# Two staging tiles instead of four for the weight quantization, and the square of y moved from hook 1 to hook 5 of a stage

## The chip, the cores and the metric

The kernel runs on the 8 cores of one Trainium2 chip (two dies of four cores). All cores run the same program on their own data, without talking to each other. The time is that of the slowest core, in device microseconds; lower is better.

## What is computed

One layer: a layernorm, a recurrent attention with ternary weights, a mixture of eight experts, and a gate.

```python
xn = layernorm(x)                                   # x: (4, 4096, 1024) f32
# bitlinear(x, W): scale = mean|W| per row, w = clip(round(W/scale), -1, 1)*scale, x @ w.T
r, k, v = sigmoid(bitlinear(xn, Wr)), bitlinear(xn, Wk), bitlinear(xn, Wv)
scale = exp(positions * log(sigmoid(decay)))
state = cumsum(k * v / clip(scale, 1e-10), axis=1) * scale
s = bitlinear(rmsnorm(r * state, ln_w), Wo)
chosen = argmax(xn @ gate_w.T)                      # one of 8 experts
ffn = xn + expert_w[chosen] @ xn                    # written as a sum over all experts, one-hot
out = x + s * silu(ffn)
```

## The kernel before, in words

A core has one of the four sequences and one half of its 4096 positions: 2048 positions of its own (xmain) and the 2048 before them (xpre), which it needs only for the running sum. Both are worked through in eight stages of 256 positions. Engine names: PE is TensorE, ACT is ScalarE, DVE is VectorE, POOL is GpSimd, SP issues most loads.

The program is a list of operations in the order in which they are emitted. Each names its engine and the buffers that it reads and writes; every engine works off its own operations strictly in that order, and waits on semaphores for the writers and readers of its buffers on other engines.

**Opening and prefix.** `emit_quant_round(m, c)` quantizes one block of 128 rows of a weight matrix: SP loads it (L250) into a staging tile; ACT takes the absolute value with its sum (L257, into sA) and the sign (L264, into sB); POOL makes two thresholds; DVE compares and multiplies (L267, L271, into qwb); PE transposes it (L277) and DVE copies the result out (L290 or L292). `quantize_matrix` does eight such rounds. It is called for wk and wv where it is defined and for both again at the bottom, so that 32 rounds come before the first layernorm. There is one sA, sB, sC and qwb; the staging tiles are four, stageQ0, stageQ1, stageP0 and stageP1, used in turn by c % 4. Then come eight prefix stages (layernorm, transposes, projections with wk and wv, product and sum). Each ends with two more rounds (blocks 2*(st%4) and 2*(st%4)+1 of wr or wo), and with one expert's weights, which POOL loads, converts and writes back to memory (escr).

**Main stages.** In stage st PE runs the eight experts with the matmuls of L610, 32 per expert, into four banks (p4 to p7); DVE takes each bank out into moe (L621 for the first expert, L626 for the others). Two tiles ebuf hold the weights. The first two experts of a stage are those left in them; each other expert's 2 MB are loaded by POOL (L591) when PE has finished the expert two before. Between the experts stand hooks with the rest of the work, numbered by the expert that they precede (index 0 to 7):

- hook 1: `emit_y`: ACT takes the sigmoid of four banks (L567, into sD), DVE multiplies with sA into sB (L571) and with sC into ybf (L573), ACT squares ybf into y2g (L575). Then, in stages above 0, `emit_gpre` (two additions of the previous stage's moe and xn_tm into stageP0 and stageP1, DVE L679), and the loads of the next tile x.
- hook 2: `emit_ln_math` of the next tile: ACT sums (L339) and squares (L348, L353), both writing sA as their unused full output; DVE L357 makes the variance; ACT Ln and Exp; DVE L380, L384; ACT writes xn_tm (L388). Then `emit_scan_ue`: DVE L512 into sA, ACT exponential into sB (L517).
- hook 3: PE transposes xn_tm (L408), ACT copies it into xn_fm (L414), and the gate follows.
- hook 4: ACT's sigmoid of stageP (L692, L693), DVE's product into sB (L697).
- hook 5: projection with wk (L501), DVE L523, eight exponentials on ACT into sA (L531); then the previous stage's output (L704, L708, L712) and the load of x into stageQ (`emit_xt_load`).
- hook 6: projection with wv, DVE L549 and the scan L555, ACT copies the carry (L561). Hook 8: projection with wr.

At the end of a stage `emit_rms_wo_out` sums y2g over the features (PE L639, ACT L646, L650), and multiplies ybf with wo (PE L664, ACT L672). It is the only reader of y2g.

Of the kernel before, what the change touches and what calls it, by code (L numbers as in the profile page):

```python
# [9 lines left out]
AF = mybir.ActivationFunctionType  # L10
# [30 lines left out]
class Prog:  # L41
# [5 lines left out]
    def op(self, engine, fn, reads=(), writes=(), kind="comp", ndma=1):  # L47
        if kind == "dma":
            assert writes, "dma ops must name their destination buffer"
        deps = []  # L50
        for b in reads:
            w = self.writer.get(b)
            if w is not None:
                deps.append(w)
        for b in writes:
            deps.extend(self.readers.get(b, ()))
            w = self.writer.get(b)
            if w is not None:
                deps.append(w)
        seen = set()  # L60
        ud = []
        for d in deps:
            if id(d) not in seen:
                seen.add(id(d))
                ud.append(d)
        h = Op(engine, fn, ud, kind, ndma, len(self.ops))
        h.semkey = writes[0] if kind == "dma" else engine
        self.ops.append(h)
        for b in reads:
            self.readers.setdefault(b, []).append(h)  # L70
        for b in writes:
            self.writer[b] = h
            self.readers[b] = []
        return h
# [37 lines left out]
def build_nc(debug_taps=False):  # L112
# [21 lines left out]
    with ExitStack() as stack:  # L134
        def sb(name, shape, dt=F32):
            return stack.enter_context(nc.sbuf_tensor(name, shape, dt))
# [9 lines left out]
        ybf = sb("ybf", [128, NCH * ST], BF16)  # L146
        y2g = sb("y2g", [128, NCH * ST], BF16)
# [6 lines left out]
        stageQ = [sb(f"stageQ{i}", [128, D]) for i in range(2)]  # L154
        stageP = [sb(f"stageP{i}", [128, D]) for i in range(2)]
# [49 lines left out]
        op = P.op  # L205

        def tap(name, ap, readkeys):
# [16 lines left out]
           writes=["gwsf"], kind="dma", ndma=NCH)  # L224
# [9 lines left out]
           reads=["decs"], writes=["sgd"])  # L234
        op("vector", lambda e: [e.tensor_scalar(dmx[:], sgd[:], 1e-7, None, ALU.max)],
           reads=["sgd"], writes=["dmx"])
        op("scalar", lambda e: [e.activation(Lc[:], dmx[:], AF.Ln)],
           reads=["dmx"], writes=["Lc"])
        op("vector", lambda e: [e.tensor_scalar(nLc[:], Lc[:], -1.0, None, ALU.mult)],
           reads=["Lc"], writes=["nLc"])  # L240
# [3 lines left out]

        def emit_quant_round(m, c):
            wTm = wT[m]
            sg = (stageQ + stageP)[c % 4]
            skey = ("stageQ0", "stageQ1", "stageP0", "stageP1")[c % 4]
            op("sync", lambda e, m=m, c=c, sg=sg: [
                e.dma_start(sg[:], w_h[m][c * 128:(c + 1) * 128, :])],  # L250
                writes=[skey], kind="dma")
            qta = sA[:, 0:D]
            qtb = sB[:, 0:D]
            qwq = sC[:, 0:D]
            qwbf = qwb[:]
            op("scalar", lambda e, sg=sg, qta=qta: [
                e.activation(qta, sg[:], AF.Abs, accum_out=qa[:, 0:1])],  # L257
               reads=[skey], writes=["sA", "qa"])
            op("gpsimd", lambda e: [
                e.tensor_scalar(qs[:], qa[:], 1.0 / D, _eps, ALU.mult, ALU.max),  # L260
                e.tensor_scalar(qsh[:], qa[:], 0.5 / D, 0.5 * _eps, ALU.mult, ALU.max)],
               reads=["qa"], writes=["qs", "qsh"])
            op("scalar", lambda e, sg=sg, qtb=qtb: [
                e.activation(qtb, sg[:], AF.Sign)],  # L264
               reads=[skey], writes=["sB"])
            op("vector", lambda e, qwq=qwq, qta=qta: [
                e.tensor_scalar(qwq, qta, qsh[:, 0:1], qs[:, 0:1],  # L267
                                ALU.is_ge, ALU.mult)],
               reads=["sA", "qsh", "qs"], writes=["sC"])
            op("vector", lambda e, qwbf=qwbf, qwq=qwq, qtb=qtb: [  # L270
                e.tensor_tensor(qwbf, qwq, qtb, ALU.mult)],  # L271
               reads=["sC", "sB"], writes=["qwb"])
            for q in range(2):
                bank = pb[q]

                def trq(e, q=q, bank=bank, qwbf=qwbf):
                    return [e.matmul(bank[:, i2 * 128:(i2 + 1) * 128],  # L277
                                     qwbf[:, (4 * q + i2) * 128:(4 * q + i2 + 1) * 128],
                                     ident[:], start=True, stop=True)
                            for i2 in range(4)]  # L280
                op("tensor", trq, reads=["qwb", "ident"], writes=[f"p{q}"])

                def evq(e, q=q, bank=bank, m=m, c=c, wTm=wTm):
                    ins = []
                    for i2 in range(4):
                        kc = 4 * q + i2
                        dst = wTm[:, kc * D + c * 128: kc * D + (c + 1) * 128]
                        src = bank[:, i2 * 128:(i2 + 1) * 128]
                        if m == "wo":
                            ins.append(e.tensor_scalar(dst, src, lnw[:, kc:kc + 1], None, ALU.mult))  # L290
                        else:
                            ins.append(e.tensor_copy(dst, src))  # L292
                    return ins
                op("vector", evq, reads=[f"p{q}", "lnw"], writes=[m + "T"])

        def quantize_matrix(m):
            for c in range(8):
                emit_quant_round(m, c)
# [266 lines left out]
        def emit_y(rb0=4):  # L565
            op("scalar", lambda e, rb0=rb0: [
                e.activation(sD[:, 2 * i * ST:(2 * i + 2) * ST],  # L567
                             pb[rb0 + i][:, 0:512], AF.Sigmoid)
                for i in range(4)],
                reads=[f"p{rb0 + i}" for i in range(4)], writes=["sD"])  # L570
            op("vector", lambda e: [e.tensor_tensor(sB[:], sD[:], sA[:], ALU.mult)],  # L571
               reads=["sD", "sA"], writes=["sB"])
            op("vector", lambda e: [e.tensor_tensor(ybf[:], sC[:], sB[:], ALU.mult)],  # L573
               reads=["sC", "sB"], writes=["ybf"])
            op("scalar", lambda e: [e.activation(y2g[:], ybf[:], AF.Square)],  # L575
               reads=["ybf"], writes=["y2g"])

        esched = []
        for _p in range(NST):
# [96 lines left out]
        def emit_gpre(st, pp):  # L676
            for j in range(NSUB):
                op("vector", lambda e, j=j, pp=pp: [
                    e.tensor_tensor(stageP[j][:], moe[0][:, j * D:(j + 1) * D],  # L679
                                    xn_tm[pp][:, j * D:(j + 1) * D], ALU.add)],  # L680
                    reads=["moe0", f"xn_tm{pp}"], writes=[f"stageP{j}"])

        def emit_xt_load(st):
            def ldxt(e, st=st):
                return [e.dma_start(stageQ[j][:],
                                    xmain_h[st * ST + j * 128: st * ST + (j + 1) * 128, :])
                        for j in range(NSUB)]
            op("sync", ldxt, writes=["stageQ0", "stageQ1"], kind="dma", ndma=NSUB)
# [35 lines left out]
        for st in range(NST):  # L724
# [15 lines left out]
            reads=["tcols"], writes=["tc2"])  # L740
        op("vector", lambda e: [
            e.tensor_tensor(tcols[:, 0:16], tc2[:, 0:16], tc2[:, 16:32], ALU.add)],
            reads=["tc2"], writes=["tcols"])
        op("vector", lambda e: [
            e.tensor_tensor(carry[:], tcols[:, 0:8], tcols[:, 8:16], ALU.add)],
            reads=["tcols"], writes=["carry"])
# [4 lines left out]
        def front_A(st):  # L751
            pp = st % 2
            emit_transposes(pp)
            emit_gate(pp)
# [21 lines left out]
        def mk_hooks(st):  # L776
            pp0 = (st - 1) % 2

            def h1():
                emit_y(rb0=0)  # L780
                if st > 0:
                    emit_gpre(st - 1, pp0)
                if st + 1 < NST:
                    emit_ln_load(st + 1, (st + 1) % 2, xmain_h, prefix=False)

            def h2():
                if st + 1 < NST:
                    emit_ln_math(st + 1, (st + 1) % 2, xmain_h, prefix=False)
                    emit_scan_ue(st + 1, (st + 1) % 2)

            def h3():
                if st + 1 < NST:
                    front_A(st + 1)

            def h4():
                if st > 0:
                    emit_tail2a(st - 1, pp0)

            def h5():
                if st + 1 < NST:  # L800
                    front_B(st + 1)
                if st > 0:
                    emit_tail2b(st - 1, pp0)
                emit_xt_load(st)

            def h6():
                if st + 1 < NST:
                    front_C(st + 1)

            def h8():  # L810
                if st + 1 < NST:
                    front_D(st + 1)
            return {1: h1, 2: h2, 3: h3, 4: h4, 5: h5, 6: h6, 8: h8}
# [93 lines left out]
```

How the kernel before makes its waits and increments, by code:

```python
    def emit(self, eng_name, eng, sems):  # L91
        last = {}
        for h in self.ops:
            if h.engine != eng_name:
                continue
            for d in h.deps:
                if (h.engine == "tensor" and d.engine == "tensor"
                        and d.kind != "dma"):
                    continue
                if not d.awaited or d.cnt <= last.get(d.semkey, 0):
                    continue
                eng.wait_ge(sems[d.semkey], d.cnt)
                last[d.semkey] = d.cnt
            insts = h.fn(eng)
            if h.kind == "dma":
                for i in insts:
                    i.then_inc(sems[h.semkey], 16)
            elif h.awaited:
                insts[-1].then_inc(sems[h.engine], 1)
# [717 lines left out]
        @block.sync  # L827
        def _(sync):
            P.emit("sync", sync, sems)
            sync.wait_ge(sems["outhbm"], P.totals["outhbm"])
            if debug_taps and "taphbm" in sems:
                sync.wait_ge(sems["taphbm"], P.totals["taphbm"])
```

## Time and profile before

| what | value |
|---|---|
| three runs | 1269.89, 1271.43, 1271.35 us, median 1271.35 |
| profiled execution | 1266.76 us |
| spans of its cores | 1255.3 to 1264.8 us |
| busy share on the page | PE 72%, DVE 55%, ACT 36%, POOL 7% |
| DMA | 196.23 MB, mean 155 GB/s |
| opening and prefix | up to about 483 us; then eight stages of 95 to 98 us |

A busy share is an average over parts that are bound by different engines. In the opening, which the slices of 1 to 5 on the page show, PE is nearly idle; in the main stages it is busy nearly throughout. A row of the timeline gives the start in us, the duration in us, engine, line, operation, the tile written and the tiles read, how many instructions were merged, and in brackets the idle time of the engine before it and what ended it.

### The profile page before, as it was taken

Reading aid. Unit: us, or ns where it says so; the run is one execution under the profiler, and the core shown is the slowest. Engines: PE = TensorE matmul, PEld = TensorE weight load, DVE = VectorE, ACT = ScalarE, POOL = GpSimd, SP = SyncE. Lnnn points to the kernel's source line nnn. Section 1 sums busy time; section 2 is a strip of 40 time slices with the busy share of each in tenths; the row PEclk is TensorE's granted clock in tenths of the full one; section 3 lists DMA queues with packets and bytes.
Section 4 is the critical chain, followed back from the end, with each engine's and each line's share of the span. In section 5 each row is a group of like instructions: output and inputs, shape, how many; then the busy total and the mean of one; then the engine's idle time right before and its main releaser. Section 6 shows DMA issues by size and latency. Waiting matters only on the chain.

```text
span 1264.0 us, 17334 instructions; the slowest of 8 cores (1255.3 to 1264.8 us)
## 1 busy us (share of the span) xinstructions
PE 906.7 (72%) x5698; PEld 553.1 (44%) x5760; DVE 691.2 (55%) x1381; ACT 453.0 (36%) x929; POOL 86.5 (7%) x220
## 2 busy tenths in 40 slices
PE   1121236666566658899898999899899899799874
PEld 0111125455444544454454555455365365365331
DVE  4777755656665335454473473473563573563543
ACT  4444443333323254404603703703802812712102
POOL 0000001111111100000000000000000000000000
PEclk9999997777777779899899999899899999899887
DMA  4333526888768663513462662561470670470670
GB/s 136 112 105 117 175 71 134 207 198 207 196 169 203 139 149 134 200 67 125 174 206 73 232 200 75 204 225 67 169 257 34 230 249 27 178 254 12 224 242 33
DMA packets 37672, 196.23 MB, mean 155 GB/s; under 512 B 5840, under 2 KB 7888, under 8 KB 30416
## 3 DMA queue, kind: packets, MB, share of 16 engines
q0 software_dynamic: 17280, 134.23, 34.5%
q1 hardware_dynamic: 20304, 60.91, 15.0%
q8 instruction: 46, 0.75, 0.2%
q14 instruction: 42, 0.34, 0.1%
HBM read 186.73 MB, written 25.17 MB: 168 GB/s over the span
## 4 chain that ended last, share of the span: by engine, by line
PE 57%; DVE 25%; ACT 8%; issue 7%; DMA 2%; DVEq 1%; SPq 0%; ACTq 0%; POOL 0%; POOLq 0%
PE pb L610 24%; PE pb L501 24%; DVE qwb L271 5%; PE pb L664 4%; DVE sC L267 3%; DVE sC L555 2%; PE pb L277 2%; DVE wvT L292 2%; DVE wkT L292 2%; ACT xn_fm L414 2%; DVE sD L539 2%; DVE sD L549 2%; ACT sA L348 1%; PE pb L408 1%; ACT xn_tm L388 1%
## 5 line engine op out<-in xcount | busy, mean ns | idle before, releaser
L610 PE MATMUL pb<-ebuf,xn_fm 128*128 128x512 bf16 x1994 | 462.5, 391 | 47.0 <-DVE moe L626 30.9
L610 PEld LDWEIGHTS pb<-ebuf,xn_fm 128*128 128x128 bf16 x2048 | 203.6, 100 | 299.2 <-issue 78.1
L626 DVE SCALAR_TENSOR_TENSOR moe<-pb,ohb,moe 128x512 bf16<-128x512 f32 x224 | 167.8, 749 | 72.6 <-PE pb L610 57.9
L277 PE MATMUL pb<-identb,qwb 128*128 128x128 bf16 x384 | 48.5, 306 | 211.5 <-DVE qwb L271 211.5
L501 PE MATMUL pb<-xn_fm,wkT 128*128 128x256 bf16 x1024 | 134.3, 300 | 7.0 <-ACT xn_fm L414 7.0
L277 PEld LDWEIGHTS pb<-identb,qwb 128*128 128x128 bf16 x384 | 37.1, 137 | 222.8 <-issue 222.8
L501 PEld LDWEIGHTS pb<-xn_fm,wkT 128*128 128x128 bf16 x1024 | 109.0, 107 | 32.3 <-issue 8.9
L501 PE MATMUL pb<-xn_fm,wvT 128*128 128x256 bf16 x1024 | 114.4, 273 | 2.7 <-DVE sC L523 2.7
L501 PEld LDWEIGHTS pb<-xn_fm,wvT 128*128 128x128 bf16 x1024 | 100.1, 98 | 16.0 <-issue 3.0
L561 ACT COPY carryb<-sC 128x1 f32<-128x1 f32 x64 | 6.7, 187 | 216.5 <-DVE sC L555 216.5
L523 DVE SCALAR_TENSOR_TENSOR sC<-sB,pb 128x512 f32<-128x512 f32 x64 | 39.7, 682 | 80.5 <-PE pb L501 80.5
L591 POOL DMA_DIRECT2D ebuf<-escr x48 | 25.8, 537 | 734.5 <-PE pb L610 710.4
L408 PE MATMUL pb<-identb,xn_tm 128*128 128x128 bf16 x256 | 30.9, 276 | 56.4 <-ACT xn_fm L414 19.0
L621 DVE TENSOR_SCALAR moe<-pb,ohb 128x512 bf16<-128x512 f32 x32 | 24.0, 751 | 82.2 <-PE pb L610 82.2
L271 DVE TENSOR_TENSOR qwb<-sC,sB 128x1024 bf16<-128x1024 f32 x48 | 58.8, 1226 | 8.3 <-DVE sC L267 8.3
L501 PE MATMUL pb<-xn_fm,wrT 128*128 128x256 bf16 x512 | 57.2, 273 | 2.8 <-DVE sD L549 2.8
L517 ACT ACTIVATE sB<-sA 128x2048 f32<-128x2048 f32 x16 | 30.4, 1902 | 75.8 <-DVE sA L512 75.8
L414 ACT CAST xn_fm<-pb 128x512 bf16<-128x512 f32 x64 | 37.4, 584 | 55.8 <-PE pb L408 53.1
L664 PE MATMUL pb<-woT,ybf 128*128 128x512 bf16 x248 | 56.5, 387 | 0.6
L501 PEld LDWEIGHTS pb<-xn_fm,wrT 128*128 128x128 bf16 x512 | 50.0, 98 | 10.3 <-issue 3.1
L408 PEld LDWEIGHTS pb<-identb,xn_tm 128*128 128x128 bf16 x256 | 20.5, 119 | 68.3 <-issue 67.5
L257 ACT ACTIVATE sA<-stageP 128x1024 f32<-128x1024 f32 x24 | 25.4, 1057 | 53.4 <-DVE sC L267 53.0
(104 smaller groups left out, 894.6 us busy)
## 6 DMA issues: line engine op xcount, KB each, us to landing
ebuf<-escr POOLq DMA_DIRECT2D x48, 2048.0 KB, 9.3
ebuf<-ewt POOLq DMA_DIRECT2D x64, 256.0 KB, 9.3
escr<-ebuf POOLq DMA_DIRECT2D x8, 2048.0 KB, 9.2
xb<-xpre SPq DMA_DIRECT2D x16, 512.0 KB, 5.5
xb<-xmain SPq DMA_DIRECT2D x16, 512.0 KB, 11.9
stageQ<-xmain SPq DMA_DIRECT2D x16, 512.0 KB, 10.4
out<-s_sb SPq DMA_DIRECT2D x16, 512.0 KB, 5.0
stageQ<-wk SPq DMA_DIRECT2D x8, 512.0 KB, 3.8
```

The source lines that it names most:

```text
L267: e.tensor_scalar(qwq, qta, qsh[:, 0:1], qs[:, 0:1], ALU.is_ge, ALU.mult)],
L271: e.tensor_tensor(qwbf, qwq, qtb, ALU.mult)],
L277: return [e.matmul(bank[:, i2 * 128:(i2 + 1) * 128], qwbf[:, (4 * q + i2) * 128:(4 * q + i2 + 1) * 128], ident[:], start=True, stop=True) ...
L292: ins.append(e.tensor_copy(dst, src))
L408: ins.append(e.matmul(bank[:, u2 * 128:(u2 + 1) * 128], xnt[:, j * D + c * 128: j * D + (c + 1) * 128], ident[:], start=True, stop=True))
L414: e.copy(xnf[:, (2 * g) * ST:(2 * g + 2) * ST], bank[:, 0:512])],
L501: ins.append(e.matmul(bank[:, (ce % 2) * ST:(ce % 2) * ST + ST], wT[m][:, kc * D + ce * 128: kc * D + (ce + 1) * 128], xnf[:, kc * ST:(kc ...
L517: op("scalar", lambda e: [e.activation(sB[:], sA[:], AF.Exp)], reads=["sA"], writes=["sB"])
L523: e.scalar_tensor_tensor(sC[:, 2 * i * ST:(2 * i + 2) * ST], sB[:, 2 * i * ST:(2 * i + 2) * ST], CLIP_INV, pb[kb0 + i][:, 0:512], ALU.min, ...
L610: ins.append(e.matmul(bank[:, 0:512], xnf[:, kc * ST + j * 128: kc * ST + (j + 1) * 128], kbuf[:, kc * D + nh * 512: kc * D + nh * 512 + 512],
L626: e.scalar_tensor_tensor(dst, bank[:, 0:512], ohcol, src2, ALU.mult, ALU.add)],
L664: ins.append(e.matmul(bank[:, 0:512], ybf[:, kc * ST + j * 128: kc * ST + (j + 1) * 128], wT["wo"][:, kc * D + nh * 512: kc * D + nh * 512 ...
```

## The change

Two edits. In `emit_quant_round` the staging tile is chosen among two instead of four, stageQ0 and stageQ1. The operation that squares ybf into y2g is taken out of `emit_y` (hook 1) and emitted as the last operation of hook 5. No operation is added or dropped.

```diff
         def emit_quant_round(m, c):
             wTm = wT[m]
-            sg = (stageQ + stageP)[c % 4]
-            skey = ("stageQ0", "stageQ1", "stageP0", "stageP1")[c % 4]
+            sg = stageQ[c % 2]
+            skey = f"stageQ{c % 2}"
@@ emit_y
             op("vector", lambda e: [e.tensor_tensor(ybf[:], sC[:], sB[:], ALU.mult)],
                reads=["sC", "sB"], writes=["ybf"])
-            op("scalar", lambda e: [e.activation(y2g[:], ybf[:], AF.Square)],
-               reads=["ybf"], writes=["y2g"])
@@ h5
                 if st > 0:
                     emit_tail2b(st - 1, pp0)
                 emit_xt_load(st)
+                op("scalar", lambda e: [e.activation(y2g[:], ybf[:], AF.Square)],
+                   reads=["ybf"], writes=["y2g"])
```

## Rows read from the trace of the kernel before

**Rows 1.** List of cores: span and mean granted clock.

```profile
core 0: 1263.1 us, clock 0.916
...
core 4: 1255.3 us, clock 0.916
core 5: 1264.8 us, clock 0.916
```

**Rows 2.** Waits, core 5: engine, line, releaser: total us, times, longest.

```profile
ACT y2g L575 <- DVE ybf L573: 67.2, 8, 9.1
...
PE pb L610 <- DMA ebuf<-escr: 22.6, 7, 4.3
...
PE pb L408 <- ACT xn_tm L388: 15.0, 5, 7.1
```

**Rows 3.** Timeline, core 5, main stage 1.

```profile
587.88 2.28 DVE L571 TENSOR_TENSOR sB<-sD,sA 128x2048 f32<-128x2048 f32 x1
...
592.65 1.91 ACT L575 ACTIVATE y2g<-ybf 128x2048 bf16<-128x2048 bf16 x1 [8.31 <-DVE ybf L573]
594.47 1.04 ACT L339 ACTIVATE sA<-xb 128x1024 f32<-128x1024 f32 x1
...
594.94 3.32 DVE L626 SCALAR_TENSOR_TENSOR moe<-pb,ohb,moe 128x512 bf16<-128x512 f32 x4
...
596.19 7.07 PE L610 MATMUL pb<-ebuf,xn_fm 128*128 128x512 bf16 x32 [2.25 <-DMA ebuf<-escr]
...
599.60 0.35 DVE L357 SCALAR_TENSOR_TENSOR nvar<-mcol,s2c 128x1 f32<-128x1 f32 x2 [1.35 <-ACT s2c L353]
...
604.89 1.89 ACT L517 ACTIVATE sB<-sA 128x2048 f32<-128x2048 f32 x1
...
605.13 0.61 PE L408 MATMUL pb<-identb,xn_tm 128*128 128x128 bf16 x8 [1.87 <-ACT xn_tm L388]
606.69 1.91 ACT L414 CAST xn_fm<-pb 128x512 bf16<-128x512 f32 x3
...
609.96 16.36 PE L610 MATMUL pb<-ebuf,xn_fm 128*128 128x512 bf16 x64
```

**Rows 4.** Timeline, core 5, ACT behind hook 5 of stage 1.

```profile
655.24 0.84 ACT L561 COPY carryb<-sC 128x1 f32<-128x1 f32 x8 [29.12 <-DVE sC L555]
```

**Rows 5.** Windows, core 5: length, busy by engine (instructions), granted clock, DMA.

```profile
core 5: us, PE busy (x) PEld busy (x) DVE busy (x) ACT busy (x) POOL busy (x), PEclk, DMA share, GB/s
...
603.30:609.90 6.60, 1.94 (x30) 1.44 (x31) 4.25 (x10) 5.71 (x7) 0.90 (x1) 0.86 0.68 243
609.90:626.30 16.40, 16.40 (x74) 7.05 (x72) 8.29 (x15) 13.03 (x35) 0.53 (x1) 0.85 0.35 105
...
704.80:708.30 3.50, 1.65 (x33) 1.22 (x31) 0.77 (x2) 2.34 (x4) 0.53 (x1) 1.00 0.21 56
708.30:723.00 14.70, 14.10 (x71) 6.31 (x68) 6.83 (x13) 11.53 (x32) 0.53 (x1) 1.00 0.66 221
```

**Rows 6.** Waits, core 5, stage 0 (481 to 515 us).

```profile
DVE nvar L357 <- ACT s2c L353: 3.8, 1, 3.8
...
PE pb L408 <- ACT xn_tm L388: 2.1, 1, 2.1
```

**Rows 7.** Waits of core 0 (first row); timeline of core 7, stage 3.

```profile
PE pb L408 <- ACT xn_tm L388: 11.9, 4, 7.1
```

```profile
799.08 0.61 PE L408 MATMUL pb<-identb,xn_tm 128*128 128x128 bf16 x8 [0.85 <-ACT xn_tm L388]
...
803.79 15.42 PE L610 MATMUL pb<-ebuf,xn_fm 128*128 128x512 bf16 x64
```

**Rows 8.** Opening, core 5: timeline of ACT; last, time to landing of L250's loads.

```profile
12.96 1.06 ACT L257 ACTIVATE sA<-stageQ 128x1024 f32<-128x1024 f32 x1 [1.75 <-DMA stageQ<-wk]
...
22.24 1.06 ACT L264 ACTIVATE sB<-stageP 128x1024 f32<-128x1024 f32 x1 [0.20 <-DVE qwb L271]
...
30.55 1.06 ACT L257 ACTIVATE sA<-stageQ 128x1024 f32<-128x1024 f32 x1 [2.43 <-DVE sC L267]
...
DMA to landing us min/median/max: 3.4/3.5/4.0
```

## Prediction

> **What bounds the kernel now.** I read five views, in this order. The list of cores first: the run lasted 1266.76 us with a slowest core of 1264.8 us, so about 2 us lie outside the span, and core 0 is only 1.7 us shorter, core 4 9.5 us [rows 1]. A gain on core 5 alone would therefore be cut off at core 0, and both have to be worked out. The median of the runs shown, 1271.35 us, is 4.6 us above the profiled execution; I make the sum on the profiled one and take its difference over.
>
> Second, the list of waits, for the instruction that is moved. ScalarE (ACT) sits idle 67.2 us in 8 waits in front of the square at L575, until VectorE (DVE) has written ybf [rows 2]. TensorE (PE) waits at L408, the transposes of the next tile, for xn_tm from ACT, 15.0 us in 5 waits. One of them, 7.1 us, lies before the first expert; the other four make 7.9 us, about 2 us each, at the third hook of a stage.
>
> Third, the timeline of one such stage, stage 1 on core 5 [rows 3]. It shows a chain: DVE writes sB (L571) and ybf (L573), ACT squares ybf (L575, 1.91 us) and only then begins the layernorm of the next tile (L339 at 594.47); DVE waits 1.35 us at L357 for its sums; PE, done with the third expert (expert index 2) at 596.19 + 7.07 = 603.26, waits 1.87 us for xn_tm. So the square, needed only at the stage's end, stands in the chain on which PE waits.
>
 In stage 2 the gap is 3.50 us, the clock in it and behind it is 1.00, and the same matmuls fit into 14.70 us instead of 16.40 [rows 5]. The wait has a follow-up cost. Fifth, the timeline of the opening with the time that its loads take to land [rows 8]: each round is paced by DVE and ACT, and loads are early except for the first.
>
> **Edit 1, the square goes to hook 5.** Removed from its old place: 8 times 1.91 us of ACT and the wait for ybf ahead of it.
>
> Where ACT can start. L339 writes sA, which L571 reads, so it can't start before 587.88 + 2.28 = 590.16. It began at 594.47, so the head start is at most 4.3 us. It is not all usable: L357 stands in DVE's queue behind L573, the two additions of L679 and the four evictions that begin at 594.94 and take 3.32 us, hence until 598.26. L357 ran at 599.60. The gain is 599.60 - 598.3 = 1.3 us; another 3 us of head start turn into ACT idle time. From L357 on all of the chain keeps its distances, so L408 moves from 605.13 to 603.8, still 0.5 us behind PE's 603.26.
>
> What lies behind L408. The first copy L414 runs behind L517 (1.89 us) at 606.69, and the experts begin at 609.96, 4.83 us after L408. In this kind of stage all of it moves together: 1.3 us.
>
> The clock. Core 7 has a stage in which PE waited 0.85 us instead of 1.87; its 64 matmuls took 15.42 us, against 16.36 on core 5 [rows 3, 7]. A wait that shrinks to 0.5 us should buy that too: 0.9 us. Bounds: nothing, and 16.40 - 14.70 = 1.7 us as in stage 2. So 1.3 + 0.9 = 2.2 us in such a stage. The Trainium skill ("TensorE: Matmul & The Clock Gate", Part 1) says that the slow clock is the default and that activity releases it; by this rule a smaller gap can only help, and if it removed the drop entirely the sum per stage would be 1.3 + 1.7 = 3.0 us. The trace agrees in direction, 0.85 behind the long gap and 1.00 behind the short one.
>
> Stage 0 is different, since there is no L679 ahead of L357: DVE waited 3.8 us for ACT there [rows 6]. The head start is then used nearly whole (3.8 us), the wait of 2.1 us at L408 goes, and L517 is over before the transposes, so that the stretch from the transposes to the experts shrinks from 4.83 us towards the 3.50 us of stage 2 [rows 5]: 1.2 us more. Together 3.3 us, with nothing taken for the clock.
>
> Other stages. In front of the third expert PE waits for its weights 22.6 us in 7 waits on core 5, up to 4.3 us [rows 2]. Where that wait is long, in stages 2, 3 and 5, xn_tm is ready before PE: nothing there. Stage 7 has no next tile: nothing.
>
> The sum. Core 5 has stage 0 and three stages like stage 1: 3.3 + 3 x 2.2 = 9.9 us. Core 0 waits for xn_tm 11.9 us in 4 waits, of which 7.1 before the first expert [rows 7]; 4.8 us remain in 3 waits, which fit two of 2.1 us and a small one (which gives its wait and the earlier L414, about 1.3 us as well): 2 x 2.2 + 1.3 = 5.7 us.
>
> The new place. At hook 5 the square stands behind the eight exponentials of L531 and ahead of L561, in front of which ACT idles 29.12 us [rows 4]. 1.91 us fit: cost nothing. PE needs y2g only behind the last projection. If this cover were gone, the square would push L561 by 1.91 us, which only the next scan reads. A reload of the activation table would cost under 3 us and lie in the same idle time.
>
> **Edit 2, two staging tiles instead of four in the quantization.** The load of row block c now waits for the Sign (L264) of block c-2 instead of c-4. On core 5 the Sign of block 2 ran from 22.24 to 23.30; block 4 was read at 30.55 [rows 8]. The new load of block 4 thus has 7.2 us, and the loads of the opening landed after 3.5 us in the median, 4.0 us at most. 3.2 us of room at the least: cost nothing; the cover is the DVE work of two rounds. If it were gone, each of 30 rounds would pay the excess. In the prefix phase the distance becomes one whole stage instead of two, and the x loads queued on SP behind such a load move later with it, still most of a stage ahead of their reader: nothing.
>
> At the very start two loads compete instead of four. ACT waited 1.75 us for the first one [rows 8]. The gain lies between 0 and 1.75 us; I take 1.0, since half the bytes are gone and other waits are close behind. Everything in the opening hangs on this first block, so it goes through to the end.
>
> **Together:** core 5: 1264.8 - 9.9 - 1.0 = 1253.9; core 0: 1263.1 - 5.7 - 1.0 = 1256.4. Core 0 sets the end: 8.4 us less than 1264.8. Against the median: 1271.35 - 8.4 = 1263.0 us.
>
> **Rivals.**
>
> *A, the forecast.* 1263.0, chance 0.60. Own range 1258.5 to 1266.5.
>
> *B, the clock gives nothing back*, and core 0's stages get only their 1.3 us each: 3 x 1.3 + 0 from the start = 3.9 us, that is 1263.1 - 3.9 = 1259.2; core 5: 1264.8 - 3.3 - 3.9 = 1257.6. Gain 5.6 us: 1265.8. For it: the remaining gap, 0.5 + 4.8 us, is still longer than the 3.5 us of stage 2. Against it: core 7's stage. 0.17.
>
> *C, more than forecast.* The drop of the clock goes too (1.7 instead of 0.9), or the distribution of late weights over the cores is kinder to core 0: gain 12 to 16 us, 1257. For it: before, the cores differ by 9.5 us for reasons that no edit touches. 0.09.
>
> *D, the stall moves to the transfer of expert weights.* Those 22.6 us [rows 2] have one place now. If the fourth and fifth expert, reached sooner, find their weights not landed, little is left: within 2 us of before, about 1270.5. For it: the third expert's weights came up to 4.3 us after 7.07 us of matmuls, 11.4 us after their load was due. The fifth's load is due when PE has finished the third; in a stage like stage 1 it now has 0.5 + 4.83 + 7.07 = 12.4 us, in stage 0 3.5 + 7.07 = 10.6 us, 0.8 too few at worst. Against it: that is 0.8 us once and not 8; all 7 waits of this kind are those in front of the third expert. 0.10. The case that ACT's layernorm waits for something else than the square, so that the edit does nothing, is in here; [rows 3] show ACT going from the square straight to L339, with no wait for x.
>
> *E, the opposite sign: the two staging tiles are too few.* It decides at a landing over 7.2 us. Were the usual landing 9 us, 1.8 us would be missing in each of 30 rounds: 54 us, less 8.4: about 1317. For it: a first read that waits 1.75 us for its load. Against: between 20 and 140 us the loads landed after 3.4 to 4.0 us [rows 8]. 0.04. The Trainium skill ("Perfetto Trace Analysis", Optimization Strategy) says that a bubble which repeats can mean too few buffers for the next tile; it is the rule that speaks against this edit, and no such bubble is in the trace of before.
>
> **How the numbers follow.** The likeliest is A: 1263.0. What a measurement can tell from no change is about 0.2%, 2.5 us. Faster (below 1268.8): A, B and C, 0.86. Same: nearly all of D, 0.09. Slower: E and a rest of D, 0.05. The range takes in A, B, half of C and the near part of D: 1256.5 to 1269.
>
> **What the profile after would show.** ACT: L339 right behind the end of L571, ahead of the end of L573; idle time between L353 and L363 in its place; the square at hook 5 without a wait and without a reload. DVE: no wait of note at L357. PE: the waits for xn_tm at or under 0.6 us, 64 matmuls in about 15.4 us behind them. L257: no wait for stageQ beyond the first two rounds, a first read before 12.96. Wrong would be the forecast if L339 starts later than 1 us behind L571, if the gap's follow-up cost stays at 16.4 us, if L257 waits in every round, or if the slowest core is one whose stages were set by late weights throughout.

## The result, and the profile after

| what | before | after |
|---|---|---|
| median | 1269.49 us (10 runs) | 1254.11 us (10 runs) |
| ratio after/before | | 0.9892, interval 0.9866 to 0.9918 |
| profiled execution | 1266.76 us | 1254.32 us |
| mean of the eight cores' spans, over the executions | 1260.1 us | 1247.8 us |

Some executions of any kernel here are slowed by a lower clock on one die or both; they are in the medians, but not in the ratios and not in the row of means. The ratio is a gain of 13.7 us (10.4 to 17.0). The forecast was 8.4 us, a ratio of 0.993, which lies outside the interval, and 1254.11 us lies below the lower end of the range, 1256.5. The direction was right, the size was not. Of the 8.9 us between 1263.0 and 1254.1, 1.9 are the median of before, which came out lower with more runs; the other 7.0 are what these two medians gain beyond the forecast (15.4 instead of 8.4); by the ratio it is 5.3.

The list of cores of after, to be read against [rows 1]:

```profile
core 0: 1244.3 us, clock 0.921
...
core 3: 1252.8 us, clock 0.918
core 4: 1246.7 us, clock 0.922
core 5: 1251.8 us, clock 0.922
```

Core 0, which was to end last, ends 8.5 us ahead of core 3. The waits of core 3, the slowest (total us, times, longest):

```profile
ACT sA L339 <- DVE sB L571: 42.2, 7, 6.7
...
DVE nvar L357 <- ACT s2c L353: 29.1, 8, 5.5
...
ACT L363 <- DVE nvar L357: 20.7, 7, 3.6
PE pb L608 <- DMA ebuf<-escr: 12.2, 5, 2.7
...
PE pb L408 <- ACT xn_tm L388: 8.5, 5, 7.1
```

Against [rows 2]: ACT's 67.2 us of idle time have moved from the square to L339 (42.2) and L363 (20.7). The 29.1 us of DVE at L357 all lie in the prefix; in the main stages it waited 11.5 us for ACT there before, and no longer does. Behind the first 7.1 us the waits for xn_tm have gone from 8.0 to 1.4 us on this core, and from 7.9 to 4.1 us on core 5. The waits with DMA as their releaser are halved (22.6 to 12.2), but the list names only the last releaser: in stages 1 to 6 PE idles 3.1 us ahead of the third expert before and 2.4 us after, as a mean of all cores, and 1.9 us of it is a wait for DVE's evictions, which stays when the load is left out (before_no3rd, below). The timeline of core 3, stage 1, beside [rows 3]; the experts' matmuls are L608 now, their evictions L624, the additions of `emit_gpre` L677:

```profile
585.89 2.28 DVE L571 TENSOR_TENSOR sB<-sD,sA 128x2048 f32<-128x2048 f32 x1
...
588.27 1.06 ACT L339 ACTIVATE sA<-xb 128x1024 f32<-128x1024 f32 x1 [5.91 <-DVE sB L571]
588.28 2.29 DVE L573 TENSOR_TENSOR ybf<-sC,sB 128x2048 bf16<-128x2048 f32 x1
...
590.49 2.35 DVE L677 TENSOR_TENSOR stageP<-moe,xn_tm 128x1024 f32<-128x1024 bf16 x2
...
593.02 0.30 ACT L353 ACTIVATE s2c<-sq 128x1 f32<-128x1 f32 x2
593.30 3.31 DVE L624 SCALAR_TENSOR_TENSOR moe<-pb,ohb,moe 128x512 bf16<-128x512 f32 x4 [0.46 <-DVE stageP L677]
...
594.45 7.07 PE L608 MATMUL pb<-ebuf,xn_fm 128*128 128x512 bf16 x32 [2.50 <-DMA ebuf<-escr]
...
596.53 0.34 DVE L357 SCALAR_TENSOR_TENSOR nvar<-mcol,s2c 128x1 f32<-128x1 f32 x2
...
596.94 1.28 ACT L363 ACT_TABLE_LOAD   x1 [3.62 <-DVE nvar L357]
...
601.83 1.89 ACT L517 ACTIVATE sB<-sA 128x2048 f32<-128x2048 f32 x1
602.06 0.61 PE L408 MATMUL pb<-identb,xn_tm 128*128 128x128 bf16 x8 [0.54 <-ACT xn_tm L388]
...
603.63 2.58 ACT L414 CAST xn_fm<-pb 128x512 bf16<-128x512 f32 x4
...
606.76 15.63 PE L608 MATMUL pb<-ebuf,xn_fm 128*128 128x512 bf16 x64
```

L339 starts 0.10 us behind the end of L571 and beside L573. ACT has its sums at 593.32, but DVE reaches L357 only behind the four evictions, at 596.53, and with no wait. PE waits 0.54 us for xn_tm. Each of these was forecast for such a stage; over all cores the waits for xn_tm are 0 to 1.04 us, 0.6 at most was forecast. The gap behind it lasts 602.06 to 606.76, 4.70 us. The windows of the gap and of the 64 matmuls, core 3, same columns as [rows 5]:

```profile
601.50:606.70 5.20, 1.74 (x31) 1.32 (x31) 2.97 (x5) 4.45 (x6) 0.53 (x1) 1.00 0.49 173
606.70:622.40 15.70, 15.70 (x74) 6.88 (x72) 7.44 (x14) 12.30 (x34) 0.53 (x1) 0.89 0.44 174
```

The granted clock behind the gap is 0.89, a little above the 0.85 of [rows 5]: part of this stretch still runs at 1.2 GHz. The new place of the square, and the first copy of the carry, on ACT of core 3:

```profile
619.88 3.31 ACT L531 ACTIVATE sA<-iot,Lc 128x256 f32<-128x256 f32 x8
623.10 1.89 ACT L803 ACTIVATE y2g<-ybf 128x2048 bf16<-128x2048 bf16 x1
...
651.30 0.85 ACT L561 COPY carryb<-sC 128x1 f32<-128x1 f32 x8 [26.31 <-DVE sC L555]
```

It runs with no wait and no table load, and ACT still idles 26.31 us ahead of L561 (core 5 before: 29.12). It is free. In the opening, every core waits once for a staging load, the first one, 0.4 to 2.4 us; here on core 3:

```profile
13.11 1.06 ACT L257 ACTIVATE sA<-stageQ 128x1024 f32<-128x1024 f32 x1 [2.20 <-DMA stageQ<-wk]
```

So nothing waits for a staging tile in later rounds. The second waits of cores 0, 5 and 7 before (2.3, 1.7 and 0.9 us) are gone, but the first read is no earlier: 12.2 to 13.3 us over the cores, 11.8 to 13.5 before, a mean of 12.8 in both.

**Where the time went.** From the timelines I took, on all eight cores of the profiled executions, the time from the first expert's matmul of a stage to that of the next. The main stages begin at 482.9 to 486.1 us, on average at 484.5 before and 484.3 after. Stage 7 ends with its last matmul. Means over the cores, in us:

| | stage 0 | stages 1 to 6, each | stage 7 |
|---|---|---|---|
| before | 96.54 | 96.79 | 82.6 |
| after | 92.75 | 95.59 | 81.0 |

That is 3.8 + 6 x 1.2 + 1.6 = 12.6 us, and nothing from the opening.

Before has two kinds of stage. In 19 of the 48 stages 1 to 6 the third expert's weights came early: PE waited about 2 us ahead of that expert and 2 us for xn_tm, and in most of them the 64 matmuls took 16.0 to 16.8 us, 97.7 to 98.3 us in all. In most of the others the third expert began 3.1 to 4.6 us late; there was no wait for xn_tm, the gap mostly lasted 3.6 to 4.3 us and the matmuls about 14 us: 95.3 to 96.8 us. (Five lie between, with 0.4 to 0.9 us of wait for xn_tm and 96.7 to 96.8 us.) The later weights go with the shorter stage. In after 42 of the 48 stages take 95.4 to 96.3 us; five have a wait above 3 us ahead of the third expert, and they take 95.0 us on average, the others 95.7. The experiments ask what made these kinds, and what each part of the change gave.

### The profile page after: what moved, and what is told of

The parts are those of the page before. It is cut to its first block, busy times and chain, and to the rows that moved or that the text cites. A ratio compares the mean times of both kernels' runs of the same rounds, so it can differ in the third digit from the quotient of the medians.

```text
span 1252.8 us, 17404 instructions; the slowest of 8 cores (1241.6 to 1252.8 us)
## 1 busy us (share of the span) xinstructions
PE 906.6 (72%) x5760; PEld 551.7 (44%) x5760; DVE 690.1 (55%) x1381; ACT 454.1 (36%) x929; POOL 86.0 (7%) x220
## 4 chain that ended last, share of the span: by engine, by line
PE 57%; DVE 25%; issue 7%; ACT 5%; DMA 5%; DVEq 1%; SPq 0%; POOL 0%; ACTq 0%; POOLq 0%
PE pb L608 25%; PE pb L501 23%; PE pb L662 5%; DVE qwb L271 5%; DVE sC L267 3%; DVE sC L555 2%; ACT xn_fm L414 2%; PE pb L277 2%; DVE wvT L292 2%; DVE wkT L292 2%; DMA ebuf<-ewt 2%; DVE sD L539 2%; DVE moe L624 2%; DVE sD L549 1%; DMA ebuf<-escr 1%
## 5 line engine op out<-in xcount | busy, mean ns | idle before, releaser
L608 PE MATMUL pb<-ebuf,xn_fm 128*128 128x512 bf16 x2048 | 465.4, 388 | 42.4 <-DVE moe L624 30.2
L608 PEld LDWEIGHTS pb<-ebuf,xn_fm 128*128 128x128 bf16 x2048 | 202.6, 100 | 295.1 <-issue 71.4
L624 DVE SCALAR_TENSOR_TENSOR moe<-pb,ohb,moe 128x512 bf16<-128x512 f32 x224 | 167.8, 749 | 69.7 <-PE pb L608 54.1
L257 ACT ACTIVATE sA<-stageQ 128x1024 f32<-128x1024 f32 x48 | 50.8, 1058 | 99.5 <-DVE sC L267 96.3
L561 ACT COPY carryb<-sC 128x1 f32<-128x1 f32 x64 | 6.8, 188 | 203.1 <-DVE sC L555 203.1
L408 PE MATMUL pb<-identb,xn_tm 128*128 128x128 bf16 x256 | 29.2, 265 | 49.0 <-ACT xn_fm L414 20.8
L517 ACT ACTIVATE sB<-sA 128x2048 f32<-128x2048 f32 x16 | 30.5, 1903 | 77.2 <-DVE sA L512 77.2
L264 ACT ACTIVATE sB<-stageQ 128x1024 f32<-128x1024 f32 x48 | 50.6, 1055 | 19.5 <-DVE sC L523 11.8
L414 ACT CAST xn_fm<-pb 128x512 bf16<-128x512 f32 x64 | 37.4, 584 | 55.6 <-PE pb L408 52.9
L501 PEld LDWEIGHTS pb<-xn_fm,wrT 128*128 128x128 bf16 x512 | 50.1, 98 | 10.3 <-issue 3.1
## 6 DMA issues: line engine op xcount, KB each, us to landing
ebuf<-ewt POOLq DMA_DIRECT2D x64, 256.0 KB, 15.2
xb<-xpre SPq DMA_DIRECT2D x16, 512.0 KB, 10.6
xb<-xmain SPq DMA_DIRECT2D x16, 512.0 KB, 12.3
```

Of the source, the lines that this page charges most:

```text
L414: e.copy(xnf[:, (2 * g) * ST:(2 * g + 2) * ST], bank[:, 0:512])],
L501: ins.append(e.matmul(bank[:, (ce % 2) * ST:(ce % 2) * ST + ST], wT[m][:, kc * D + ce * 128: kc * D + (ce + 1) * 128], xnf[:, kc * ST:(kc ...
L608: ins.append(e.matmul(bank[:, 0:512], xnf[:, kc * ST + j * 128: kc * ST + (j + 1) * 128], kbuf[:, kc * D + nh * 512: kc * D + nh * 512 + 512],
L624: e.scalar_tensor_tensor(dst, bank[:, 0:512], ohcol, src2, ALU.mult, ALU.add)],
```

## The experiments

Ratios are against the kernel before, in the same rounds on the same chip. "Stages" is the mean over the cores and over stages 1 to 6, in us.

### One part alone: sq_only and stage_only

sq_only has the square's move alone, stage_only the staging tiles alone.

```diff
@@ stage_only
-            sg = (stageQ + stageP)[c % 4]
-            skey = ("stageQ0", "stageQ1", "stageP0", "stageP1")[c % 4]
+            sg = stageQ[c % 2]
+            skey = f"stageQ{c % 2}"
```

> The kernel before with the first edit alone: the square moved to hook 5, four staging tiles kept. Theory 1 (the square carried the whole gain): the ratio of the changed kernel, 0.989, within 0.002, and stages 1 to 6 of 95.6 us on average. Rival (the staging tiles or the order of the x loads in the prefix carry part of it): a ratio of 0.992 or more, and the first expert starting later than in the changed kernel.

> The kernel before with the second edit alone: two staging tiles, the square at hook 1. Theory 1: no change, ratio 0.998 to 1.002, stages 1 to 6 of 96.8 us on average as before, no wait of ACT for stageQ after the first round. Rival: part of the gain, 0.994 to 0.997, out of the opening or out of the phase in which the cores start their first stage.

sq_only: 1254.75 us, 0.9898 [0.9871, 0.9926]; stages 95.57, stage 0 93.55. stage_only: 1266.73 us, 0.9991 [0.9977, 1.0005]; stages 96.79; L257 waits once for a load, up to 2.1 us. The square carries the whole change. The staging tiles give at most 0.2%, and the 1.0 us forecast for them can't be told from nothing.

### The wait or the work: sq_small

The square's old place still waits for ybf, but with an eighth of the work; the rest goes to hook 5.

```diff
-            op("scalar", lambda e: [e.activation(y2g[:], ybf[:], AF.Square)],
+            op("scalar", lambda e: [e.activation(y2g[:, 0:ST], ybf[:, 0:ST], AF.Square)],
                reads=["ybf"], writes=["y2g"])
@@ h5
                 emit_xt_load(st)
+                op("scalar", lambda e: [e.activation(y2g[:, ST:], ybf[:, ST:], AF.Square)],
+                   reads=["ybf"], writes=["y2g"])
```

> The kernel before with the square at hook 1 cut to an eighth of ybf (256 of 2048 columns), the other seven eighths at hook 5. The wait for ybf stays, the 1.9 us of the square shrink to about 0.4. Theory 1 (from stage 1 on only 1.3 us of the head start could be used, since DVE reaches L357 no sooner): ACT starts L339 about 2.8 us later than in the changed kernel and yet L357 runs as early, so stages 1 to 6 are 95.6 us as in the changed kernel; only stage 0 gains less, by about 2.4 us. Ratio 0.991. Rival (the start of ACT's layernorm is what counts): about a third of the gain, ratio 0.996.

1257.69 us, 0.9922 [0.9899, 0.9945]; stages 95.7, stage 0 95.64. Its timeline, core 5, stage 3:

```profile
780.32 2.28 DVE L571 TENSOR_TENSOR sB<-sD,sA 128x2048 f32<-128x2048 f32 x1
...
785.09 0.42 ACT L575 ACTIVATE y2g<-ybf 128x256 bf16<-128x256 bf16 x1 [8.31 <-DVE ybf L573]
785.41 1.04 ACT L339 ACTIVATE sA<-xb 128x1024 f32<-128x1024 f32 x1
...
790.60 0.34 DVE L357 SCALAR_TENSOR_TENSOR nvar<-mcol,s2c 128x1 f32<-128x1 f32 x2
...
796.80 0.61 PE L408 MATMUL pb<-identb,xn_tm 128*128 128x128 bf16 x8
```

ACT still waits for ybf and starts L339 5.1 us after L571 has begun, against 2.4 us in after, yet L357 waits for nothing, 10.3 us behind L571 (after: 10.6). From stage 1 on DVE's queue is the bound, so the 1.5 us of shorter square are enough and the head start beyond them is worth nothing, as forecast. In stage 0, where no additions and so no such bound exist, the head start counts: 95.64 here, 92.75 after. That is 2.9 of the 3.2 us between the two kernels' core means (1251.0 and 1247.8).

### Twice the cost: sq_double

The square is done twice at hook 1.

> The kernel before with the square at hook 1 done twice. Two theories on the stages in which the third expert's weights come late. Turns: the two cores of a pair take turns, the one that waits for weights is ready early for the next stage; a stage set by the layernorm chain gets 1.9 us longer plus some clock, the other kind has 2 us of slack and stays, so the average of stages 1 to 6 rises by about 1.2 us and stage 0 by 1.9 to 3: ratio 1.007 to 1.009. Rival (the late weights are a property of a core's place and time and the turns a coincidence): the wait of 4 us stays where it is on the same share of stages and the slowest core, which may have any mixture, moves by 7 x 1.9 = 13 us or more, ratio 1.011 or above.

1282.1 us, 1.0111 [1.0081, 1.0141]. Each of the 48 stages takes 98.9 to 99.4 us: 2.3 more than before for 1.9 us of work. The ratio is the rival's (1.011 or above), not that of the theory of turns (1.007 to 1.009), which had given the stages with late weights 2 us of slack. The two kinds of stage have become one: even where the third expert began 3.1 to 3.4 us late, PE now waits 1.1 to 1.3 us for xn_tm as well. A late load is thus no fixed reprieve; what slack it gave to the layernorm is used up. The rival's cause is not shown by that: as all stages are equally long, no pair of cores changes turns any more, and it is one core of a pair (3, 5 and 7) that has its weights 3 us or more late in nearly every stage.

### No late weights: before_no3rd and after_no3rd

The third expert's load is left out in stages 0 to 6 of before and of after. These two kernels compute that expert with weights that lie there already, and the output is another.

```diff
-            if not needs:
+            if not needs or (g % 8 == 2 and g < 56):
                 return
```

> The kernel before without the load of the third expert's weights in stages 0 to 6 (its matmuls run on what lies in the tile, so those weights are left out of the result). Theory of turns: the late weights were what made a stage short for the layernorm chain (95.3 to 96.8 us) and the other core's stage long (98 us). Without that load no stage has late weights, every stage is set by DVE's evictions and the layernorm chain, and all of stages 1 to 6 become 98 us: although a transfer of 2 MB and all waits of 2 to 4.5 us for it are gone, the stages get longer by 1.2 us each, the spans by about 7 us, less what the lighter traffic gives elsewhere. Rival (the wait for the weights costs what the list of waits says): stages with the 4 us wait lose 2 us of it and no other gets longer, stages 1 to 6 average 95 to 96 us, ratio 0.99.

> The changed kernel without the load of the third expert's weights in stages 0 to 6 (those weights are left out of the result). Theory of turns: in the changed kernel both kinds of stage take 95.3 to 95.9 us, so nothing in stages 1 to 6 changes by more than 0.5 us, and the third expert still starts 16 us after the stage, at DVE's evictions. Rival (transfers of expert weights set the stages of the changed kernel): 1 us or more per stage.

before_no3rd: 1271.42 us, **1.0039** [1.0024, 1.0055]; stages 97.63. It moves 14.7 MB less, has lost the waits for those loads, and is slower. What is left ahead of the third expert is 1.9 us in every stage 1 to 6, with DVE's evictions (L626) as the releaser: so much of the earlier waits was never the load's. after_no3rd: 1258.16 us, 0.9933 [0.9918, 0.9948]; stages 95.58, the same as after. Its ratio is 0.4% above that of after; its last stage, where the loads are as before, took 1.9 us longer in the profiled execution, which can be chance. Windows of before_no3rd, core 0, stage 2 (first three rows: third expert, gap, 64 matmuls) and stage 3 (gap, 64 matmuls):

```profile
696.00:703.20 7.20, 6.62 (x31) 2.83 (x29) 3.30 (x11) 5.95 (x16) 0.00 (x0) 1.00 0.74 257
703.20:709.90 6.70, 2.42 (x33) 1.73 (x34) 4.07 (x9) 5.71 (x8) 0.53 (x1) 0.67 0.82 267
709.90:725.10 15.20, 15.20 (x67) 6.75 (x66) 7.40 (x14) 12.05 (x33) 0.53 (x1) 0.92 0.40 134
799.90:806.60 6.70, 2.19 (x33) 1.61 (x34) 4.09 (x9) 5.73 (x8) 0.97 (x1) 0.84 0.70 221
806.60:822.90 16.30, 16.30 (x67) 7.00 (x66) 8.17 (x15) 12.87 (x34) 0.53 (x1) 0.86 0.43 144
```

Now every stage has the long gap: PE waits 2.2 us for xn_tm, and is busy 2.2 to 2.4 of 6.7 us. The clock falls in it or behind it, and the same 64 matmuls take 15.2 us when it recovers sooner and 16.3 when later; the pattern is alike on all cores, stage by stage (means 97.83, 96.72, 97.83, 98.55, 96.94, 97.89). This explains the kinds of before: a late load lets PE wait ahead of the third expert instead of behind it. In before (stages 1 and 2 of core 3, whose rows stand in the section on the prediction) that costs 1.9 us of wait and, at the lower clock, 8.75 instead of 7.07 us for the expert, and gives back 1.9 us at L408, 1.2 in the gap and 2.4 in the 64 matmuls: 3.6 paid, 5.5 saved, 1.9 us net, the difference of the two stages (97.8 and 95.9; over all stages the kinds differ by 1.3, below).

The pair also gives the clean price of the change where no weights are late: 97.63 - 95.58 = 2.05 us per stage. L408 comes 1.33 us earlier in the stage, the gap from L408 to the experts is 0.15 us shorter, the 64 matmuls take 15.48 instead of 16.05. The forecast was 1.3 + 0.9 = 2.2.

### Which core ends last: before_st7_free and after_st7_free

All weight loads of the last stage are left out, so that its experts are computed with the two that lie there; the output is another.

```diff
-            if not needs:
+            if not needs or g >= 56:
                 return
```

> The kernel before without the six loads of expert weights in stage 7 alone (left out of the result: its experts run on what lies in the tiles). Theory: the spans of the cores of one execution differ (1255 to 1265 us) mostly by stage 7, 77.5 us on one core of a pair and 84 to 86 on the other, since there the loads follow each other every 7 us and two cores compete. Without them stage 7 is 75 to 78 us on all cores, the cores' spans lie within 4 us of each other, and the slowest falls by 7 us, ratio 0.994. Rival (the spread comes from the stages before): the spread stays above 7 us.

> The changed kernel without the loads of expert weights in stage 7 alone (left out of the result). Theory: as above, all cores within 4 us, slowest 1246. The distance to the same edit on the kernel before is then the gain of stages 0 to 6 alone, undisturbed by stage 7: 3.8 + 6 x 1.2 = 11 us, and the same on every core within 2 us, which is what a sum by core (5.7 on one, 9.9 on another) did not say. Rival: the cores gain by different amounts, as they did in the sum.

before_st7_free: 1250.89 us, 0.9881 [0.9853, 0.9909]; the last stage takes 69.5 us on average instead of 82.6, where 75 to 78 was expected, and so twice the expected 7 us are gone. In the profiled execution the spans lie within 3.2 us instead of 9.5 (1245.2 to 1248.4), in the other three within 4.3 to 6.5 us. after_st7_free: 1243.96 us, 0.9821 [0.9798, 0.9844], spans 1234.0 to 1242.7. So before's differences between cores come mostly from the last stage, whose six loads set its time. The trace of before says it too: its stages 0 to 6 sum to 675.6 to 678.9 us on all cores, its stage 7 takes 77.5 to 86.2 us. What I expected of after_st7_free failed: 11 us gain and 4 us of spread were written down, 9.0 us (means of the cores, 1246.7 to 1237.7) and 8.7 us of spread came. Its stage 0 lasted 91.7 to 97.3 us: six cores waited 3.6 to 4.3 us for the third expert's weights there. Stages 1 to 6 were 95.7.

### Further: exp_late, one_quant, late_one_quant

exp_late is after with the exponential L517 emitted behind the transposes' copies, so that L414 needn't stand behind it (in [rows 3] it does). one_quant is after without the first of the two quantizations of wk and wv, whose results the second writes again: 16 of 32 rounds. late_one_quant has both.

```diff
@@ exp_late, h3
                 if st + 1 < NST:
-                    front_A(st + 1)
+                    emit_transposes((st + 1) % 2)
+                    emit_scan_exp()
+                    emit_gate((st + 1) % 2)
@@ one_quant
-        quantize_matrix("wk")
-        quantize_matrix("wv")
-
```

> The changed kernel with ACT's exponential L517 emitted behind the four copies of the transposes (hook 3, ahead of the gate) instead of ahead of them (end of hook 2). Theory: in the stretch from the transposes to the fourth expert (4.7 us) PE waits 1.7 us for the first copy because the 1.9 us exponential is ahead of it; the stretch falls to 3.6 us as in the stages where xn_tm was long ready, 1.1 us for each of 7 stages, plus up to 1 us of clock: 7 to 12 us less than the changed kernel. Rival: the fifth expert's weights become the bound (they landed up to 11.4 us after their load was due) and take back most of it: 0 to 3 us.

> The changed kernel with wk and wv quantized once instead of twice (16 rounds instead of 32). Each round takes 4.83 us, so 77 us less, and nothing else moves: the experts' stages stay at 95.6 us. With two staging tiles: no wait of ACT for a load after the first rounds. If the opening had hidden a load of the prefix, less than 75 us would go.

> The changed kernel with the exponential behind the copies and with one quantization instead of two: both experiments together. The exponential took 1.1 us off the mean of stages 1 to 6 but nothing off the slowest core; with the quantization 87 us went. Sum of both: ratio 0.930, between 0.926 and 0.932; a version with less variance between a pair's cores would come out lower.

exp_late: 1254.55 us, 0.9902 [0.9884, 0.9921], no better than after, where 7 to 12 us were expected, though the gap went from 4.7 to between 3.6 and 4.1 us, the stages from 95.6 to 94.5, and the mean of the cores from 1247.8 to 1241.9. The slowest core kept its time (1253.4 to 1252.5): on core 3, the slowest of the profiled execution, two stages took 97.3 and 97.7 us. The longer is its stage 3; first two rows of PE, then POOL's load of the last expert's weights with its time to landing, then DVE:

```profile
831.09 7.07 PE L612 MATMUL pb<-ebuf,xn_fm 128*128 128x512 bf16 x32
841.57 8.75 PE L612 MATMUL pb<-ebuf,xn_fm 128*128 128x512 bf16 x32 [3.41 <-DVE moe L628]
...
824.87 0.53 POOL L593 DMA_DIRECT2D ebuf<-escr  x1 [13.37 <-PE pb L612]
DMA to landing us min/median/max: 11.0/11.0/11.0
...
828.57 1.23 DVE L710 TENSOR_TENSOR s_sb<-stageQ,sD 128x1024 f32<-128x1024 f32 x1 [4.82 <-DMA out<-s_sb]
...
835.53 5.25 DVE L559 TENSOR_TENSOR_SCAN sC<-sD,carryb,z 128x256 f32<-128x256 f32 x8
840.70 3.29 DVE L628 SCALAR_TENSOR_TENSOR moe<-pb,ohb,moe 128x512 bf16<-128x512 f32 x4
```

The last expert of the stage waits 3.41 us there (1.8 in most stages), and not for its weights: they landed at 824.87 + 11.0 = 835.8, 5.7 us before it began. It waits for the bank that DVE's eviction L628 of the expert before sets free, at about 841.4. That eviction stands behind the scan L559, and DVE is late because the addition L710 waited 4.82 us for the previous stage's output to be stored out of s_sb. So this is not rival D. Over all cores and stages 0 to 6 of exp_late, one expert behind the third waited over 1 us for weights (1.2 us, core 2, stage 5). The other long stage of core 3 began its third expert 3.9 us late, for weights. Why the slowest core gains nothing while the mean falls by 5.9 us isn't settled by this.

one_quant: 1179.15 us, 0.9313 [0.9296, 0.9331]; the stages are as in after, and the first expert begins 78.4 us earlier (77 forecast). late_one_quant: 1169.69 us, **0.9223** [0.9195, 0.9251], the fastest version here, 84 us below after and by its ratio 98 below before. It came out below the 0.926 to 0.932 expected: the later exponential, which alone gave the slowest core nothing, gave 11 us here (1177.4 to 1166.0, mean of the slowest cores). That is not explained.

## Why the prediction was wrong in size

**What held.** L339 right behind L571; L357 bounded by DVE's queue; a small wait for xn_tm (at most 1.0 us, 0.6 forecast); the square free at hook 5; edit 2 free in the later rounds. The price of a stage without late weights, 2.2 us, measured 2.05: 1.33 of the 1.3 for L408, and the clock's part at 0.57 instead of 0.9. Stage 0, 3.3 us, measured 3.8.

**The step that failed** is the one that counts the stages: "Where that wait is long, in stages 2, 3 and 5, xn_tm is ready before PE: nothing there", and from it "Core 0 sets the end". It took the pattern of late weights in one execution as a property of each core. It is none. For core 0 it forecast 5.7 us, for core 5 9.9; from the start of stage 0 to that of stage 7 they gained 10.3 and 9.0. Most of what was missing on core 0 is its stage 0, for which the sum had nothing, since the third expert began 4.5 us late there: 4.3 us. Its other such stages, 1, 2 and 4, gained 0.7 us together. The timeline of PE in before, core 2, stages 1 and 2 (first expert pair, third expert):

```profile
582.13 13.98 PE L610 MATMUL pb<-ebuf,xn_fm 128*128 128x512 bf16 x64
599.99 8.75 PE L610 MATMUL pb<-ebuf,xn_fm 128*128 128x512 bf16 x32 [3.88 <-DMA ebuf<-escr]
...
677.64 13.98 PE L610 MATMUL pb<-ebuf,xn_fm 128*128 128x512 bf16 x64
...
693.82 7.07 PE L610 MATMUL pb<-ebuf,xn_fm 128*128 128x512 bf16 x32 [2.20 <-DMA ebuf<-escr]
```

and core 3:

```profile
580.70 13.98 PE L610 MATMUL pb<-ebuf,xn_fm 128*128 128x512 bf16 x64
596.95 7.07 PE L610 MATMUL pb<-ebuf,xn_fm 128*128 128x512 bf16 x32 [2.27 <-DMA ebuf<-escr]
...
678.53 13.98 PE L610 MATMUL pb<-ebuf,xn_fm 128*128 128x512 bf16 x64
...
696.72 8.75 PE L610 MATMUL pb<-ebuf,xn_fm 128*128 128x512 bf16 x32 [4.21 <-DMA ebuf<-escr]
```

In stage 1 core 2 starts 1.4 us later and gets its weights late; its stage is therefore short (95.5 against 97.8), it starts stage 2 ahead of core 3, and now core 3 is late. Cores 0 and 1, 4 and 5, 6 and 7 show such turns too, though not in every stage. The loads themselves say the same. Counted from each core's own start, in all 28 cases of before (four pairs, stages 0 to 6) the core that issued the third expert's load later waited longer for it to land: 9.8 us against 8.3 on average. In before, after and the four kernels with one of their two edits or without stage 7's loads, where the two times differ by more than 0.3 us, that holds in 134 of 136 cases, and in 165 of 236 when each core is set beside one of another pair. No run took one core of a pair away, so it is a strong pattern and not a test. The Trainium skill ("HBM Reference", introduction) says that the memory is shared between pairs of cores, and the trace is in line with that.

With such turns, all cores lose and gain alike, and the price is a mean. Over the stages 1 to 6 of the three kernels with the square in its old place (before, stage_only, before_st7_free), 84 of 144 had a wait for weights above 3 us and took 96.19 us, the other 60 took 97.51. With the square moved (after, sq_only, after_st7_free) only 25 of 144 had one, at 95.40, and the others took 95.66. So a stage with late weights was worth 0.8 us and not nothing, and most such stages ceased to be. The same six kernels show how late the later load is: it landed after 9.8 us where the pair's loads were issued 0.5 to 1.5 us apart, after 8.7 us at 2.3 to 3.5 us and after 8.3 us beyond that, with 8.1 to 8.3 us for the earlier one. In before the starts of a pair are 1.1 us apart on average and change order 19 times in 28; a core with late weights has a shorter stage and catches up. In after both kinds of stage take about the same time; the starts are 2.3 to 5.1 us apart on cores 0 to 5 from stage 1 on (575.7 and 578.8 on cores 0 and 1), and one pair, 6 and 7, changes order once. This fits all the rows and wasn't tested by a run. What is shown is the size: with late weights taken away from both kernels the stage gains 2.05 us, with them 1.2, and the 0.85 between is what late weights had already given to before.

**The sum again,** as a mean of the cores. By my own prices it would have been 3.3 + 6 x 2.2 x 60/144 + 1.0 = 9.8 us; cutting it at core 0 made it 8.4 (1.4 too few). Stages 1 to 6 gave 7.2 instead of 5.5 (+1.7), stage 0 0.5 more, the opening 1.0 less, stage 7 1.6 more: 12.6 us by the profiled executions, 12.3 by the mean of all. Stage 7's part has no cause that I could find; its mean was 79.4 to 82.9 us among kernels that differ in nothing of it, so it can be chance. The ratio's 13.7 us agree with 12.3 within its interval.

**The rivals.** B fell: the clock gives back 0.57 us a stage. D did not happen: in stages 0 to 6 of after no expert behind the third waited over 1 us for its weights. Single waits of 1.2 us of that kind stand in exp_late and in stage 0 of after_st7_free (core 5). E fell with stage_only. The size was that of C (12 to 16 us), and of its two causes the second, the distribution of late weights, is the nearer one, on all cores and not on core 0 alone. The clock's drop did not go: the 64 matmuls take about 15.6 us behind the long gap of after, against 14.0 behind a short one.

## What to carry to other kernels

Before a sum is made per core, see whether the same stage has different lengths on different cores and whether they take turns; if so, price each kind and weigh it by how often it occurs, and don't let the core that looks worst in one execution cut the gain. A wait in the list isn't a cost until it is seen what the other waits would be without it: taking away 14.7 MB of loads with their waits made this kernel 0.4% slower. Nor is a wait laid to a load before the load's landing has been looked at: the last expert of exp_late waited 3.41 us with its weights long there. An operation whose result is needed late belongs behind the chain that the busiest engine waits for, and its own duration is what counts when another queue bounds the chain.

## What was not expected of the hardware

A wait of TensorE ahead of a block of matmuls and the same wait behind it have different prices: by the rows above, 6.7 us with 2.2 to 2.4 us of work in them are followed by 64 matmuls in 15.2 or 16.3 us at a granted clock of 0.92 or 0.86, a gap of 3.65 us by the same matmuls in 14.0 us. The Trainium skill ("TensorE: Matmul & The Clock Gate", HAM oscillation) tells of a kernel in which a wait for data in each tile throttled the clock each time; the trace agrees in that the clock fell in all the stages shown with the long gap, and adds that it can be cheaper to have the wait elsewhere. Cores that share nothing in the program ran stages of 95.3 and 97.8 us side by side and changed places. The core of a pair that asked for its 2 MB about 1 us later got them 1.5 us slower, one that asked 4 us later did not. And before's slowest core was made in its last stage: with no loads there, 9.5 us of spread became 3.2.
